# A two-level-precision LoRA feed-forward kernel: one of Strassen's sums moved from a DMA to VectorE, the load queue reordered, and batch 0's adapter choice moved behind its seventh product

### What does this kernel compute?

```python
y = jnp.einsum('bsi,boi->bso', x, weight[adapter_ids])          # W, 1024 x 1024 per batch
logits = y_flat @ gate_w.T + expert_bias                         # 4 experts
one_hot = jax.nn.one_hot(jnp.argmax(logits, axis=-1), 4)
base_out = jnp.einsum('bth,oh->bto', y, W_up)
z = jnp.einsum('nh,erh->ner', y_flat, lora_A)
d = jnp.einsum('ner,ehr->neh', z, lora_B)
out = x + base_out + jnp.einsum('neh,ne->nh', d, one_hot)
```

### What was edited?

- T2 = T3 + B11 was built by loading B11 a second time into T2's place and adding T3 with an SBUF-to-SBUF accumulating DMA. Now VectorE adds the two, at the sixth block of batch 1's first product. Two 512 KB loads and two 512 KB accumulating transfers are gone.
- On SyncE's queue lora_b and the bias go ahead of W's fifth block, batch 1's x comes behind block 6 and ahead of B12, and W's blocks stand earlier between the quarters.
- The negatives and the splits of the quarters on ScalarE and VectorE are moved accordingly: those for T3 and T1 three blocks and one block later, B11's split into batch 1's first product, T2's low part behind it.
- Batch 0's seven products run without its choice between them. Its transposes stand behind the second inner step of batch 1's first product, its four LoRA products behind that product, with rows added there. The PSUM banks of u, v and p are one tensor, so that batch 1 can take pairs of banks that aren't neighbours.
- Batch 1's row additions on such pairs are split in two (`apart`), and batch 0's rows are stored one step later.

Hunks that only rename or adjust a count or a wait are left out.

```diff
@@ -146,13 +146,11 @@
             return ctx.enter_context(nc.psum_tensor(name, [P, 512], F32))
 
         ps_y = [bank(f"ps_y{i}") for i in range(2)]
-        def banks(name):
-            return ctx.enter_context(nc.psum_tensor(name, [P, 2, 512], F32))
-
-        ps_u, ps_v, ps_p = (banks(f"ps_{n}") for n in ("u", "v", "p"))
+        ps_six = ctx.enter_context(nc.psum_tensor("ps_six", [P, 6, 512], F32))
+        ps_u, ps_v, ps_p = (ps_six[:, 2 * n:2 * n + 2, :] for n in range(3))
         def banks_of(b):
 
-            return (ps_p, ps_v, ps_u) if b == 1 else (ps_u, ps_v, ps_p)
+            return (ps_six[:, 1:4:2, :], ps_p, ps_six[:, 0:3:2, :]) if b == 1 else (ps_u, ps_v, ps_p)
 
         def raw_x(b):
             return x_raw_1 if b == 1 else x_raw
...
@@ -314,24 +313,19 @@
             i = adapter(0)
             i = load_blocks(0, 4, i)
             sp.dma_start(gl_raw[:, 0:2 * Q, :], gl[:, :, :]).then_inc(gl_in, 16)
-            i = load_blocks(4, 6, i)
-            load_quarter(B12, 0, 1)
-            i = load_blocks(6, 7, i)
-            load_x(1)
-            i = load_blocks(7, 8, i)
-            load_quarter(B11, 0, 0)
-            i = load_blocks(8, 9, i)
-            for j in range(2):
-                sp.dma_start(up_raw(T2, pair(j)), part_of_up(0, 0, j)).then_inc(b11_in[j], 16)
-            i = load_blocks(9, 11, i)
             for k in range(4):
                 sp.dma_start(lb_raw[k * ER:(k + 1) * ER, :], lora_b[:, :]).then_inc(lb_in, 16)
             sp.dma_start(bias_sb[:, :], bias[:, :]).then_inc(bias_in, 16)
-            i = load_blocks(11, 13, i)
+            i = load_blocks(4, 7, i)
+            load_x(1)
+            i = load_blocks(7, 9, i)
+            load_quarter(B12, 0, 1)
+            i = load_blocks(9, 10, i)
+            load_quarter(B11, 0, 0)
+            i = load_blocks(10, 14, i)
             load_quarter(B21, 1, 0)
-            i = load_blocks(13, 15, i)
             load_rows(0)
-            i = load_blocks(15, 16, i)
+            i = load_blocks(14, 16, i)
             load_quarter(B22, 1, 1)
             i = load_blocks(16, 21, i)
             load_rows(1)
@@ -375,10 +369,6 @@
                 pool.wait_ge(negated, neg_count(T3, j))
                 pool.dma_start(up_raw(T3, pair(j)), part_of_up(1, 1, j), accum_op=ALU.add).then_inc(sum_in[T3, j], 16)
             for j in range(2):
-                pool.wait_ge(b11_in[j], 16)
-                pool.wait_ge(sum_in[T3, j], 16)
-                pool.dma_start(up_raw(T2, pair(j)), up_raw(T3, pair(j)), accum_op=ALU.add).then_inc(sum_in[T2, j], 16)
-            for j in range(2):
                 pool.wait_ge(negated, neg_count(T1, j))
                 pool.dma_start(up_raw(T1, pair(j)), part_of_up(0, 1, j), accum_op=ALU.add).then_inc(sum_in[T1, j], 16)
             for j in range(2):
...
@@ -465,18 +459,15 @@
                             act.wait_ge(gl_sum, 1)
                             gate_high(2)
                             gate_high(3)
-                        if c == 3:
-                            for j in range(2):
-                                negative(T3, B12, j)
                         if c in (4, 5):
                             for q in (2 * c - 8, 2 * c - 7):
                                 x_hi(1, q)
                         if c == 6:
                             for j in range(2):
-                                negative(T1, B11, j)
+                                negative(T3, B12, j)
                         if c == 7:
                             for j in range(2):
-                                quarter_hi(B11, j)
+                                negative(T1, B11, j)
                     if b == 1:
 
                         if c == 0:
@@ -490,13 +481,15 @@
                             y_hi_part(0, A22)
                         if c == 2:
                             y_hi_part(0, S4)
-                            lora_b_hi()
-                        if c in (3, 4):
-                            quarter_hi(T3, c - 3)
-                        if c == 5:
+                            quarter_hi(B11, 0)
+                        if c == 3:
+                            quarter_hi(B11, 1)
+                        if c in (4, 5):
+                            quarter_hi(T3, c - 4)
+                        if c == 6:
                             for j in range(2):
                                 negative(T4, T2, j)
-                        if c == 6:
+                        if c == 7:
                             for j in range(2):
                                 quarter_hi(T2, j)
 
@@ -583,6 +576,12 @@
                 dve.tensor_tensor(up_lo(q, pair(j)), up_raw(q, pair(j)), up_hi(q, pair(j)).bitcast(F32),
                                   ALU.subtract).then_inc(up_ready, 1)
 
+            def sum_t2(j):
+                dve.wait_ge(sum_in[T3, j], 16)
+                dve.wait_ge(up_raw_in[unit_of(B11, j)], 16)
+                dve.tensor_tensor(up_raw(T2, pair(j)), up_raw(T3, pair(j)), up_raw(B11, pair(j)), ALU.add
+                                  ).then_inc(t2_sum, 1)
+
             def gate_low(n):
                 q, m = GATES[n]
                 dve.wait_ge(gl_hi_ready, n + 1)
@@ -615,12 +614,17 @@
                 dve.tensor_tensor(y_parts[:, p, :, 1, :], full, y_parts[:, p, :, 0, :].bitcast(F32),
                                   ALU.subtract).then_inc(y_ready, 1)
 
-            def add_row(b, t, j, ps, after=0):
+            def add_row(b, t, j, ps, after=0, apart=False):
                 part = slice(j * HALF, (j + 1) * HALF)
                 if after:
                     dve.wait_ge(row_step, b * ROWS + after)
                 row = rows_of(b)[:, t, part].rearrange("p (h n) -> p h n", h=2)
-                dve.tensor_tensor(row, ps, row, ALU.add).then_inc(row_step, 1)
+                if apart:
+
+                    dve.tensor_tensor(row[:, 0, :], ps[:, 0, :], row[:, 0, :], ALU.add)
+                    dve.tensor_tensor(row[:, 1, :], ps[:, 1, :], row[:, 1, :], ALU.add).then_inc(row_step, 1)
+                else:
+                    dve.tensor_tensor(row, ps, row, ALU.add).then_inc(row_step, 1)
 
             def choose(b):
                 def link(i, ins):
...
@@ -694,10 +700,13 @@
                             y_lo_part(0, 6, A22)
                         if c == 4:
                             y_lo_part(0, 7, S4)
-                            lora_b_lo()
-                        if c >= 5:
+                        if c == 5:
                             for j in range(2):
-                                quarter_lo(UP_ORDER[c - 5], j)
+                                sum_t2(j)
+                            dve.wait_ge(t2_sum, 2)
+                        if c in (6, 7):
+                            for j in range(2):
+                                quarter_lo(UP_ORDER[c - 6], j)
 
             def rest_of_s2(b):
                 dve.wait_ge(y_full_ready, (b + 1) * OC)
...
@@ -758,23 +771,23 @@
 
             def second_product_0():
 
+                quarter_lo(T2, 0)
+                after_product_1(0)
+                quarter_lo(T2, 1)
                 quarter_lo(B21, 0)
-                after_product_1(0)
+                after_product_2(0)
                 quarter_lo(B21, 1)
                 quarter_lo(T1, 0)
-                after_product_2(0)
+                after_product_3(0)
                 quarter_lo(T1, 1)
-                after_product_3(0)
                 for j in range(2):
                     quarter_lo(T4, j)
-                after_product_4(0)
+                row_11_of_7(0)
                 for j in range(2):
                     quarter_lo(B22, j)
                 y_lo_part(1, 1, A11)
-                row_11_of_7(0)
-                rows_of_lora(0)
+                after_product_4(0)
                 y_add(1, S3, A11, A21, ALU.subtract)
-                after_product_7(0)
 
             def second_product(b):
                 last = b == B - 1
@@ -783,11 +796,23 @@
                     y_add(1, S2, A22, S3, ALU.subtract, slice(0, Q - 1))
                 rest_of_s2(b)
                 y_lo_part(b, 2, S3)
+                if b == 1:
+
+                    dve.wait_ge(out_done, 1)
+                    add_row(0, 0, 0, out_cols(ps_p), after=1)
+                    after_product_1(1)
+                    dve.wait_ge(product_done, PARTS)
                 y_add(b, S4, A12, S2, ALU.subtract)
                 y_add(b, S1, A21, A22, ALU.add)
                 dve.wait_ge(y_sum, b * SUMS + 5)
                 y_lo_part(b, 3, S2)
-                after_product_1(b)
+                if b == 1:
+                    dve.wait_ge(out_done, 2)
+                    add_row(0, 1, 1, in_halves(ps_y[1][:, :]), after=7)
+                    row_of_lora_3(0)
+                    after_product_7(0)
+                else:
+                    after_product_1(b)
                 y_lo_part(b, 4, A12)
                 y_lo_part(b, 5, S1)
                 y_lo_part(b, 6, A22)
@@ -915,13 +940,15 @@
```

(54 more changed lines are left out.)

### What did one profiled run look like?

The page is one execution under the profiler, slowest core; times in us unless marked ns, Lnnn a source line. Parts: engine busy times, 40 slices in busy tenths (PEclk is TensorE's granted clock), DMA queues, the critical chain, the costliest instruction groups (busy, mean ns, idle before and its releaser), DMA issues.

```text
span 382.3 us, 5964 instructions
## 1 busy us (share of the span) xinstructions
PE 361.7 (95%) x2167; PEld 322.7 (84%) x2167; DVE 278.0 (73%) x561; ACT 164.6 (43%) x325; POOL 9.9 (3%) x19
## 2 busy tenths in 40 slices
PE   7994988497999999999999999999999999999996
PEld 6883777486988899888988899888998889888996
DVE  4765686788987788757985778857985679847674
ACT  5775763642533552146512553145602454135300
POOL 0011102200000000000000000000000000000000
PEclk9999899999999999999999999999999999999999
DMA  7999999960103892167504762058603764070002
GB/s 256 399 379 271 308 353 357 296 147 37 75 0 117 305 379 79 76 225 269 203 0 166 273 220 114 36 204 312 220 3 128 248 237 159 0 274 3 0 2 110
DMA packets 20796, 69.21 MB, mean 181 GB/s; under 512 B 2336, under 2 KB 2720, under 8 KB 20768
## 3 DMA queue, kind: packets, MB, share of 16 engines
q1 hardware_dynamic: 18816, 63.60, 45.6%
q0 software_dynamic: 1664, 4.19, 5.7%
q10 hardware_dynamic: 288, 1.05, 0.8%
HBM read 59.39 MB, written 8.39 MB: 177 GB/s over the span
## 4 chain that ended last, share of the span: by engine, by line
PE 80%; DMA 11%; issue 3%; DVE 2%; ACT 1%; SPq 1%; POOL 0%; ACTq 0%; POOLq 0%; DVEq 0%
PE ps_y L866 25%; PE ps_y L869 13%; PE ps_u L877 10%; DMA w_raw<-w_dram 8%; PE ps_p L877 6%; PE ps_v L877 6%; DMA thin_raw<-w_up_dram 3%; PE ps_u L885 3%; PE ps_u L887 3%; PE ps_u L883 3%; PE ps_y L847 2%; PE ps_v L883 2%; PE ps_v L887 2%; PE ps_v L885 2%; PE ps_u L933 1%
## 5 line engine op out<-in xcount | busy, mean ns | idle before, releaser
L866 PE MATMUL ps_y<-x_hilo,w_hi 128*128 128x512 f32 x512 | 162.5, 399 | 8.1 <-DVE x_hilo L564 4.5
L869 PEld LDWEIGHTS ps_y<-x_hilo,w_lo 128*128 128x128 f32 x512 | 97.0, 189 | 22.9
L869 PE MATMUL ps_y<-x_hilo,w_lo 128*128 128x256 f32 x512 | 101.3, 279 | 0.0
L577 DVE TENSOR_TENSOR w_lo<-w_raw,w_hi 128x512 fp32r<-128x512 f32 x126 | 81.3, 688 | 19.3 <-ACT w_hi L406 18.4
L866 PEld LDWEIGHTS ps_y<-x_hilo,w_hi 128*128 128x128 f32 x512 | 79.0, 190 | 9.8 <-DVE w_lo L577 4.7
L406 ACT CAST w_hi<-w_raw 128x512 fp32r<-128x512 f32 x126 | 71.9, 623 | 9.7 <-DMA w_raw<-w_dram 9.6
L428 ACT COPY small<-ps_y 128x256 f32<-128x256 f32 x64 | 23.7, 371 | 91.6 <-PE ps_y L869 91.6
L600 DVE TENSOR_TENSOR y_raw<-ps_y,small 128x256 f32<-128x256 f32 x56 | 23.7, 424 | 44.5 <-ACT small L428 44.5
L877 PE MATMUL ps_u<-wide_hi,y_parts 128*128 128x256 f32 x240 | 42.5, 289 | 2.3 <-issue 2.3
L432 ACT CAST y_parts<-y_raw 128x512 fp32r<-128x512 f32 x53 | 30.9, 619 | 20.5 <-DVE y_raw L609 20.5
L877 PEld LDWEIGHTS ps_u<-wide_hi,y_parts 128*128 128x128 f32 x240 | 35.3, 188 | 2.5 <-issue 2.5
(11 more groups left out here) (96 smaller groups left out, 394.3 us busy)
## 6 DMA issues: line engine op xcount, KB each, us to landing
w_raw<-w_dram SPq DMA_DIRECT2D x64, 512.0 KB, 5.1
rows<-x_dram SPq DMA_DIRECT2D x16, 512.0 KB, 5.9
out_dram<-rows SPq DMA_DIRECT2D x15, 512.0 KB, 2.6
x_raw<-xT_dram SPq DMA_DIRECT2D x14, 512.0 KB, 5.0
wide_raw<-w_up_dram SPq DMA_DIRECT2D x6, 512.0 KB, 14.0
thin_raw<-w_up_dram SPq DMA_DIRECT2D x4, 512.0 KB, 12.3
thin_raw<-w_up_dram POOLq DMA_DIRECT2D x4, 512.0 KB, 11.7
x_raw<-xT_dram ACTq DMA_DIRECT2D x2, 512.0 KB, 4.3
```

The lines of the kernel that those rows point to most:

```text
L577: dve.tensor_tensor(w_lo[:, n % RAWS, part], w_raw[:, n % RAWS, part], w_hi[:, n % RING, part].bitcast(F32), ALU.subtract).then_inc(w_read ...
L866: pe.matmul(ps_y[c % 2][:, :], w_hi[:, n % RING, i * P:(i + 1) * P], hilo_x(b)[:, :, i, :], start=(i == 0), stop=False)
L869: last = pe.matmul(ps_y[c % 2][:, S:2 * S], w_lo[:, n % RAWS, i * P:(i + 1) * P], hilo_x(b)[:, 0, i, :], start=False, stop=(i == KC - 1))
```

### What were the times without the change?

| | before |
|---|---|
| median of 3 runs | 383.4 us (382.67 to 384.09) |
| the profiled execution's own time | 384.13 us |
| its span | 382.3 us, granted clock 0.996 |
| busy: TensorE, VectorE, ScalarE, GpSimd | 361.7, 278.0, 164.6, 9.9 us |
| DMA | 69.21 MB, mean 181 GB/s |
| TensorE idle from 28 to 100 us, from a table of windows | about 16 us |
| TensorE idle from 200 to 380 us | 0.7 us |

### Did it help?

New time over old: 0.9743, so faster.

| | before | after |
|---|---|---|
| median | 383.32 us (382.67 to 384.09) | 373.69 us (372.30 to 374.32) |
| ratio, 95% interval | | 0.9743 [0.9709, 0.9777] |
| the profiled execution's own time | 384.13 us | 372.30 us |
| its span | 382.3 us | 370.5 us |
| DMA moved | 69.21 MB | 67.11 MB |

The changed kernel is 9.6 us faster. Its profiled execution was its fastest, 1.4 us under its median, and that of the kernel before was 0.8 us over its own, so the two spans differ by 11.8 us, 2.2 us more than the medians.

What follows compares the result with a forecast made beforehand. TensorE was taken to bound the kernel, the change acting on its waits for operands in the first 95 us. 7.5 + 7.5 - 3 gave 12 us less, 371.5 us, with a range of 367.0 to 378.5 us.

Steps and rivals of the forecast that it cites:

- Batch 1's blocks get 7.5 of 10.1 us back.: Batch 1's eight blocks, 31.71 to 64.61 us: 10.1 us are lost there, of which 7.5 us were expected back.
- a wait for batch 1's x: In batch 1's blocks: one wait for this operand, said to hold 4.5 of the 10.1 us lost there.
- Batch 0's products get 7.5 of 9.4 us back, since no choice, LoRA product or late T4 stands between them.: Batch 0's seven products, 64.61 to 95.14 us: of 9.4 us lost, about 7.5 come back, with nothing standing between them.
- the late T4: Between batch 0's products: one of three things said to stand there no longer; no size of its own was given.
- The sum is 7.5 + 7.5 - 3.: Whole kernel: 7.5 us from batch 1's blocks, 7.5 from batch 0's products, less 3 in batch 1's products, 12 us.
- The last term, batch 1's products: Batch 1's products: they take over the LoRA products, about 1 us, and wait about 2 us for rows and splits.
- T3's later negative: In batch 1's blocks: it may hold ScalarE a little, part of the loss not expected back; no size given.
- batch 0's blocks: Batch 0's eight blocks, 8.92 to 31.71 us, 22.8 us before the change; no gain or cost was named there.

### Why the prediction came out, and where its steps were wrong

The forecast was 371.5 us, 12 us faster, with a range of 367.0 to 378.5; the measured median is 373.69 us, 9.6 us faster. The main cause of the gain is T2's sum moved from GpSimd's accumulating DMAs to VectorE, together with the new order of SyncE's queue. With these two parts and the choice left in its old place the kernel took 374.3 us; with the sum alone it took 380.5, with the queue order alone 388.3, against 383.3 before. Neither does it alone: added up, the single parts would be 2.1 us slower. The time came out, but two of its reasons were read wrongly or only in part, and one cost was missing.

Starts and lengths of the stages in the profiled executions, in us, each counted from TensorE's first matmul in it ("both" has the sum and the order, with the choice as before):

| | before | sum alone | order alone | both | all (changed) | choice alone |
|---|---|---|---|---|---|---|
| batch 1's blocks begin | 31.7 | 32.6 | 35.6 | 33.1 | 33.9 | 32.5 |
| batch 1's blocks take | 32.9 | 33.5 | 25.5 | 25.1 | 24.9 | 32.7 |
| batch 0's seven products take | 30.4 | 25.5 | 38.2 | 25.5 | 21.5 | 26.5 |
| batch 1's seven products take | 21.5 | 21.5 | 21.5 | 21.5 | 24.3 | 24.3 |
| batch 2 begins | 116.5 | 113.1 | 120.7 | 105.2 | 104.6 | 116.0 |

The order shortens batch 1's blocks; the sum shortens batch 0's products, and without it the order lengthens them by 7.8 us.

**"Batch 1's blocks get 7.5 of 10.1 us back."** The size was right, in the profiled executions 8.1 us (32.9 to 24.8). The reason was read wrongly: the forecast said that 4.5 us were lost at a wait for batch 1's x, as the row names a write of x's low part. The chain of waits of the kernel before tells what that write stood behind:

```profile
19.82 15.20 DMA w_raw<-w_dram
...
35.11 0.62 ACT w_hi L406
...
35.83 0.48 DVE w_lo L577
...
36.44 0.68 DVE w_lo L577
37.12 0.61 DVE x_hilo L564
...
37.87 0.91 PE ps_y L866 x2
```

x had been issued at 10.1 and 10.6 us and had landed by 22.4 us. What was late was W's tenth block, issued at 19.8 us behind x itself, two quarters of w_up and the second copy of B11, and landed at 35.0. Its split stands ahead of x's in the program order of VectorE. In the changed kernel x is issued even later, at 11.4 us, and that wait is gone, since W's tenth block lands at 30.5 us. The clock was part of it: it was 0.57 from 38 to 42 us, right behind that wait, and 1.00 throughout the same stage after, which is worth some 1.7 us (4 us at 0.57 instead of 1). Another part may be lora_b: in the kernel before the DMA engines moved only 184 GB/s from 34 to 38 us, full as they were, while its four loads (landed at 35.9 to 40.7 us) and T3's second accumulating transfer were on their way. The new order takes them out of that stretch; no run separates this from the places of W's blocks.

**"Batch 0's products get 7.5 of 9.4 us back, since no choice, LoRA product or late T4 stands between them."** The stage gave 8.8 us, 1.3 more than forecast, and the cause named holds for less than half of it. With the choice moved, alone or on top of the other two parts, batch 0's products are 3.9 or 4.0 us shorter: two waits, 1.14 and 1.01 us, and the work of the transposes and LoRA products. But 2.8 us of that come back in batch 1's products, and the whole kernel shows no gain that can be told from nothing: 383.08 us with the choice alone moved, ratio 0.9988 [0.9972, 1.0004], and with everything but the choice 0.6 us more than with everything, within the intervals. The other 4.8 us, which nothing gives back, were T2's row of transfers, of which the forecast named only the late T4 at its end. Timelines of GpSimd and of ScalarE in the kernel before:

```profile
46.12 1.22 POOL L380 DMA_DIRECT2D wide_raw<-wide_raw  x1 [12.63 <-DMA wide_raw<-w_up_dram]
57.69 1.23 POOL L380 DMA_DIRECT2D wide_raw<-wide_raw  x1 [10.35 <-issue]
58.43 1.45 POOL L383 DMA_DIRECT2D thin_raw<-w_up_dram  x1
67.92 0.86 POOL L383 DMA_DIRECT2D thin_raw<-w_up_dram  x1 [8.04 <-issue]
```

```profile
67.63 1.06 ACT L424 ACTIVATE thin_raw<-wide_raw 128x1024 f32<-128x1024 f32 x1 [6.97 <-DMA wide_raw<-wide_raw]
68.60 0.35 ACT L428 COPY small<-ps_y 128x256 f32<-128x256 f32 x1
```

GpSimd issued T2's second half 11.6 us behind the first, and it landed only at 67.6 us. ScalarE, which wanted it for T4's negative, stood 6.97 us, and copied the result of batch 1's seventh block only then. VectorE stood behind that copy, and behind it in VectorE's order stood T3's low part, for which TensorE waited 2.9 us, and, behind three more splits, the addition of the first product's rows (75.43 to 76.11 us), for which it waited 2.3 us. With T2's sum alone moved, the products took 25.5 us instead of 30.4. It also explains why the queue order alone was slower: T3's negative is then later, the row of transfers starts at 35.9 instead of 22.8 us, T2's second half lands at 72.9 us, and TensorE waited 11.7 us at one place.

Why the two parts need each other follows. T2's sum alone leaves W's last blocks behind the quarters (batch 1's last landed at 56.2 us, where it lands at 48.8 in the changed kernel, and the products began at 66.1 us, later than before). The queue order alone brings the blocks but delays T2. The bytes of the load hardly matter: with the sum on VectorE and the second 1 MB load of B11 put back the kernel took 374.65 us, 1.0 us more. The Trainium skill, "DMA: Bandwidth & Descriptors", section "SWDGE vs HWDGE vs iDMA", says that a transfer that accumulates has to be issued by GpSimd; in this trace all accumulating transfers are indeed GpSimd's. The change takes T2's two out of the row by adding on VectorE.

**"The sum is 7.5 + 7.5 - 3."** The last term, batch 1's products, came out at 2.8 us, though split otherwise: 1.7 us of work and 1.1 of waits, where the forecast had 1 and 2. The forecast also held that T3's later negative might hold ScalarE a little; ScalarE stood 1.68 us for T3's second half at 55.4 us. What was missing is batch 0's blocks, which the forecast held to be unchanged: they took 2.2 us longer in the profiled execution. lora_b's loads now stand ahead of W's fifth block, which ScalarE awaited for 3.12 us, and its split, 1.04 us on ScalarE and 1.22 on VectorE, stands in program order ahead of the copy and the add that free TensorE's PSUM bank. With lora_b loaded and split later the wait was gone and the kernel took 372.0 us, 1.7 us less, with overlapping intervals; in its profiled execution batch 0's products began only 0.8 us earlier.

**What stays open.** The profiled execution of the changed kernel (372.3 us) is below its median by 1.4 us, and its four times spread over 2.0 us. One possible reason is the clock: with the queue order alone there is the same new wait (2.6 us at 20 us), and the clock was 0.60 in the 4 us from 24 us on, while it was 1.00 there in the changed kernel's profiled execution. An execution in which it fell would be some 1.6 us longer (4 us at 0.60). But the mean granted clocks of the four executions don't bear this out alone: 372.3 us at 0.999, 373.4 at 0.994, 374.0 at 1.000, 374.3 at 0.995. So the clock is at most a part of the spread, and the cause stays open. Nor is it settled whether the move of the choice brings anything on top of the rest: the stages show 1.1 us, the medians 0.6 us, within the intervals. What holds GpSimd's transfers back is open too: the kernel is built with `dynamic_dma_scratch_size=1024`, and whether another value lets the row go out sooner, with T2 left in it, wasn't tried.

Last, the kernels with the queue order alone and with both parts differ, beside T2, in the place of T4's negative and of T2's low parts in the orders of ScalarE and VectorE; how much of the 14 us between them is due to that wasn't measured.

### What carries over to other kernels?

The instruction that ends a wait is the last of an in-order list: follow it back through the chain to the transfer that the list really stood at before naming the operand (here W's tenth block and not x, T2's DMA and not T3's low part). Where one engine's DMAs go out one behind the other, count the places in that row, not only the bytes: two of them, with their bytes and the second load, were worth 14 us in one order of the loads (388.3 against 374.3 us), a megabyte on another queue 1 us. Parts of a change that relieve two limits in series have to be tried together, as either alone may look like little or like a loss; and whatever is moved ahead in a full queue, or to the front of an engine's list, has to be booked as a cost there (lora_b's loads and split made a wait of 2.4 us at 20 us, and batch 0's blocks took 2.2 us longer). Work that moves from one stage to the next is gained only in its waits: the choice gave 3.9 us in one stage and took 2.8 in the other.

### What did the runs show of the hardware?

- GpSimd's accumulating transfers of 512 KB went out in a slow row: in the kernel before at 22.8, 32.4, 46.1, 57.7, 58.4, 67.9, 68.5 and 71.8 us, at four places 9.5 to 13.7 us apart with GpSimd idle between, and their medians from issue to landing were 10.6 to 11.7 us. Five of the eight went out 0.3 us behind the landing of an earlier one of the row. T2's first half, issued at 46.1 us, is one of them: what its own two semaphores stand for had landed by 32.1 us, and T3's second half, which it doesn't read, landed at 45.9. The Trainium skill, "DMA: Bandwidth & Descriptors", section "Anatomy of one DMA — SWDGE (gpsimd) path", gives a fit of 2.0 us + bytes / 436e3, which would be 3.2 us for 512 KB, an estimate from that page. The trace doesn't agree while SyncE's queue keeps the DMA engines full: 10.6 us for the SBUF-to-SBUF ones, and the measurement decides.
- The DMA rate was 298 GB/s from 10 to 20 us in the changed kernel, with lora_b's four loads of 128 KB and the bias there, and 398 GB/s in the kernel before, where they come later, at DMA shares of 1.03 and 1.00. With them issued behind W's seventh block it was 328. No run leaves them out.
- In the 4 us from 24 us on, behind a wait of TensorE that ended at about 22.5 us, the granted clock was 0.60 after a wait of 2.6 us, 1.00 after one of 2.4 us and 0.61 after one of 2.1 us, in three kernels; after a wait of 11.7 us it was 0.50 over 4 us and 0.77 in the next 4. Of the two levels, 1.2 and 2.4 GHz, the 0.50 is the lower throughout.
